# Order of indirect DMA issue on GpSimd in the flow stage of a graph network: gathers and scatters in groups of eight

### Which function is being tuned?

```python
def _mlp(h, W1, b1, W2, b2):
    h = jax.nn.relu(h @ W1 + b1)
    return h @ W2 + b2
past, future = edge_index[0], edge_index[1]          # src, dst
x_p, x_f = x[past], x[future]
flow_fwd = jnp.concatenate([x_f, x_p, edge_attr], axis=1)
flow_bwd = jnp.concatenate([x_p, x_f, edge_attr], axis=1)
flow_processed = _mlp(jnp.concatenate([flow_fwd, flow_bwd], axis=0), Wf1, bf1, Wf2, bf2)
dest = jnp.concatenate([future, past], axis=0)
flow_total = jax.ops.segment_sum(flow_processed, dest, num_segments=x.shape[0])
return _mlp(flow_total, Wn1, bn1, Wn2, bn2)
```

### Which lines change?

Before, GpSimd issued four gathers of chunk (i, 0), four scatters of (i-1, 1), four gathers of (i, 1), four scatters of (i, 0). After, it issues four gathers of (i, 0), four gathers of (i, 1), four scatters of (i-1, 0), four scatters of (i-1, 1). The last pair's scatters stand behind the loop. Every wait inside `gather` and `send` and every other engine's program stay as they are.

```diff
                     ).then_inc(gathered[u], 16)
-                if started(i) or u:
-                    send(*before(i, u))
+                if started(i) and u:
+                    send(i - 1, 0)
+                    send(i - 1, 1)
+
+            def send_last(i, u):
+                send(i, 0)
+                send(i, 1)
             for u in range(2):
                 nc.gpsimd.iota(spare[u][:, :], [[P, T]], base=E + CHS + u * CH, channel_multiplier=1,
                                allow_small_or_imprecise_dtypes=True).then_inc(spare_ready, 1)
             n = turns_of(pool, loops, 0, 2)
-            turns(pool, n, gather, send)
+            turns(pool, n, gather, send_last)
```

### Where does the old version spend its time?

How to read it: one execution, slowest core, us unless ns; L and a number is a source line. 1 busy time by engine, 2 the same in 40 slices (tenths; PEclk the granted TensorE clock), 3 DMA queues, 4 the chain that set the end, 5 groups by cost and what they waited for, 6 DMA issues and landing times. The chain is left out here.

```text
span 17299.9 us, 268904 instructions
## 1 busy us (share of the span) xinstructions
PE 10469.3 (61%) x47159; PEld 7882.5 (46%) x47159; DVE 8600.6 (50%) x25221; ACT 3262.1 (19%) x9988; POOL 12067.7 (70%) x12770
## 2 busy tenths in 40 slices
PE   4555555554455454545666666666666666666699
PEld 3444444444444444444344444444444444444498
DVE  5555555556555555555434333343433434434386
ACT  2222222222000000001122222222222222222211
POOL 6777777774777777775477777777777777777700
PEclk6666666666555555555688878788888888888798
DMA  2111111112111111111111111111111111111254
GB/s 41 16 16 16 16 15 15 15 15 72 15 15 15 15 15 15 15 15 11 38 43 43 43 43 43 43 43 43 43 43 43 43 43 43 43 43 43 43 154 120
DMA packets 1851894, 627.58 MB, mean 36 GB/s; under 512 B 1594120, under 2 KB 1694648, under 8 KB 1851066
## 3 DMA queue, kind: packets, MB, share of 16 engines
q0 software_dynamic: 401952, 415.22, 10.8%
q1 hardware_dynamic: 1448152, 211.95, 7.9%
q10 hardware_dynamic: 1762, 0.12, 0.0%
HBM read 510.07 MB, written 149.53 MB: 38 GB/s over the span
## 5 line engine op out<-in xcount | busy, mean ns | idle before, releaser
L969 PE MATMUL conv_agg<-conv_wx,conv_hot 128*128 128x193 f32 (+1 forms) x12544 | 3972.2, 492 | 3945.8 <-DVE conv_wx L909 3945.8
L969 PEld LDWEIGHTS conv_agg<-conv_wx,conv_hot 128*128 128x128 f32 x12544 | 3292.0, 309 | 4625.7 <-DVE conv_wx L909 3487.9
L1319 POOL DMA_INDIRECT backward_rows<-flow_bwd,flow_idx x3136 | 3081.3, 983 | 958.1 <-issue 955.6
L877 POOL DMA_INDIRECT conv_rows<-h_rows,conv_srci x3136 | 2961.8, 944 | 1046.8 <-issue 915.4
L1330 POOL DMA_INDIRECT flow_qp<-qp_rows,flow_srci x3136 | 3002.7, 958 | 962.7 <-issue 821.9
L877 POOL DMA_INDIRECT conv_rows<-in_x,conv_srci x3136 | 2965.4, 946 | 992.7 <-issue 939.1
L1485 PE MATMUL flow_hid_p<-flow_qp,ident 128*128 128x512 f32 x1568 | 1181.5, 844 | 1803.9 <-DMA flow_qp<-qp_rows,flow_srci 1801.5
L901 DVE TENSOR_TENSOR Z<-Z,conv_agg 64x193 f32 (+1 forms) x1568 | 518.7, 331 | 2813.4 <-PE conv_agg L969 2807.8
L909 DVE TENSOR_TENSOR conv_wx<-conv_rows,conv_wgt_p 128x768 f32<-128x768 f32 (+1 forms) x1568 | 1391.8, 888 | 495.1 <-DMA conv_rows<-h_rows,conv_srci 365.4
L1432 ACT ACTIVATE flow_hot_t<-flow_hot_p 128x512 f32<-128x512 f32 x784 | 468.2, 597 | 6053.1 <-PE flow_hot_p L1470 6053.1
L1461 PE MATMUL flow_sum_p<-flow_hot,flow_fwd 128*65 128x128 f32 x6272 | 1048.7, 321 | 826.9 <-ACT flow_fwd L1418 826.9
(11 more groups left out here) (281 smaller groups left out, 13401.1 us busy)
## 6 DMA issues: line engine op xcount, KB each, us to landing
bwd_rows<-backward_rows SPq DMA_DIRECT2D x436, 264.0 KB
conv_rows<-in_x,conv_srci POOLq DMA_INDIRECT x3136, 2.4
conv_rows<-h_rows,conv_srci POOLq DMA_INDIRECT x3136, 2.4
flow_qp<-qp_rows,flow_srci POOLq DMA_INDIRECT x3136
backward_rows<-flow_bwd,flow_idx POOLq DMA_INDIRECT x3136, 2.3
conv_srci<-edges_src SPq DMA_DIRECT2D x1568, 2.0 KB
conv_dsti<-edges_dst SPq DMA_DIRECT2D x1568, 2.0 KB
conv_ea<-edges_ea SPq DMA_DIRECT2D x1568, 6.0 KB
```

The lines of the kernel that those rows point to most:

```text
L877: pool.indirect_dma_start(out=rows[u][:, j, :], out_offset=None, in_=table[:, :], in_offset=bass.IndirectOffsetOnAxis(ap=srci[u][:, j:j + ...
L969: last = nc.tensor.matmul(agg[u][:, 0:W], hot[u][:, j, :], wx[u][:, j, :], start=(j == 0), stop=(j == T - 1))
L1319: pool.indirect_dma_start(out=bwd_dram[:, :], out_offset=bass.IndirectOffsetOnAxis(ap=idx[u][:, j:j + 1].bitcast(U32), axis=0), in_=bwd[u] ...
```

### How long did it take before?

| | before |
|---|---|
| time, median of 3 runs | 17291.46 us (17290.55 to 17291.96) |
| the profiled execution: time / span | 17301.81 us / 17299.9 us |
| POOL (GpSimd) busy | 12067.7 us (70% of the span) |
| PE (TensorE matmul) busy | 10469.3 us (61%) |
| DVE (VectorE) busy | 8600.6 us (50%) |
| ACT (ScalarE) busy | 3262.1 us (19%) |
| mean granted TensorE clock | 0.707 of full speed |
| gathers in the flow stage (L1330) | 3136, busy 3002.7 us |
| scatters in the flow stage (L1319) | 3136, busy 3081.3 us |

### What was expected?

GpSimd's issuing bounds the flow stage at 20.41 us before; after, a one-turn loop of waits takes 26.1 us a pair, 5.65 us more, times 392 pairs 2,210 us. Forecast 19,450 us, range 18,200 to 20,000 us.

### Faster or slower?

The edit cost 11.8% of the run time.

The changed kernel takes 19329.86 us (median of 4 runs, 19328.69 to 19331.54) against 17291.71 us before (median of 4 runs, 17290.55 to 17295.82): ratio 1.1177, 95% interval 1.1163 to 1.1190, 2,038 us slower. The difference lies in the flow stage. Between the first and the last gather of that stage there were 7,985 us before (8421.9 to 16407.2) and are 10,003 us now (8419.3 to 18421.9).

A forecast was written before the change was run, and what follows sets the result against it.

The forecast's parts named there:

- the ring: Flow stage, waits from VectorE to TensorE to GpSimd and back, closing in one turn: 26.1 us a pair, 5.65 us more.
- That GpSimd was the limit and the change could gain nothing by itself: Flow stage: sixteen indirect DMAs of about 1.27 us fill the 20.41 us turn; another order can't take less.
- The sum of the ring: Flow stage, one turn: issues, landing, VectorE, TensorE and semaphores together 26.1 us a pair.
- four gathers and four scatters: GpSimd's gathers of (i, 1) and scatters of (i-1, 0): half of 20.41 us, 10.2 us.
- landing: From the scatter's end at 12007.16 to 12008.42: 1.3 us.
- TensorE from rank to the end of `hidden`: TensorE's part of the loop, 12014.83 to 12025.18: 10.35 us, mostly at the low clock.
- semaphores: Two semaphores in the loop, about 0.4 us, an estimate.
- That TensorE would run at the low clock: TensorE idles some 5 us a turn before chunk (i, 1), hence the low clock; all low adds some 2 us.
- the case at the high clock: TensorE's part 7.0 us instead of 10.35, the loop 22.7 us, the time about 18,200 us.
- The prediction's strongest argument for no loss: VectorE's and TensorE's work overlaps the issues, loop under 20.4 us, time about 17,290 us; within 0.2% 0.04, faster 0.02.

### Why was the prediction right?

**The cause.** The change made a ring of waits close within one turn of the loop (chunks (i, 0) and (i, 1)), where it had taken two. VectorE writes the positions (`flow_idx`) of chunk (i, 0) only when the scatters of (i-1, 0) have landed, and goes on to chunk (i, 1) only then; TensorE needs VectorE for chunk (i, 1); the gathers of (i+1, 1) need TensorE, which must have read their buffer; and the scatters of (i, 0) now stand right behind those gathers. Before, the scatters behind them were those of (i+1, 0), and the same chain had two turns, 40.8 us. `hidden` of (i, 1) then ended at 12025.18, 12.9 us before the gathers of (i+1, 1):

```profile
12038.07 0.98 POOL L1330 DMA_INDIRECT flow_qp<-qp_rows,flow_srci  x1 [0.30 <-issue]
```

After the change the ring took 25.06 and 26.10 us in turn, where sixteen issues take 20.4 us, and 5.17 us in the mean times 392 turns are 2,027 of the 2,038 us lost. With VectorE's write of `flow_idx` moved behind its work on the next chunk's keys, and GpSimd's order left at eight and eight, the kernel took 17249.46 us: the whole loss was gone. That is the run that shows the cause.

**That GpSimd was the limit and the change could gain nothing by itself: held, but for 0.3%.** Before, GpSimd idled 0.31 us in the mean ahead of each gather and scatter of the stage, and sixteen of them took the whole turn of 20.4 us. The prediction took sixteen issues in another order to cost the same. They cost a little less: a gather behind a scatter took 0.98 us and one in the row of gathers 0.94, a scatter behind a gather 1.00 and later ones 0.97. In the kernel with the ring cut the issues of the stage sum to 45 us less than before (2979.3 + 3059.4 against 3002.7 + 3081.3 us), and it was 44 us faster than the kernel before (17249.46 against 17293.48 us, measured beside it; ratio 0.9972, 0.9962 to 0.9983). With gathers and scatters in fours, as before, the issues were back at 2998.4 + 3079.2 us and the time at 17289.74. In the changed kernel this gain is there too, under a loss some 45 times as large.

**The sum of the ring: 26.1 us predicted, 26.10 measured in one turn, 25.06 in the next.** The prediction added up what lies between one write of `flow_idx` and the next in the same buffer. The terms, predicted and measured: four gathers and four scatters 10.2 and 9.82 us (the prediction took half of a turn and with it one gap of 0.30 too many); landing 1.3 and 1.25; VectorE 3.8 and 3.81; TensorE from rank to the end of `hidden` 10.35 and 10.38; semaphores 0.4 and 0.84. The first and the last err in opposite directions and cancel. The term that was mis-sized is TensorE's in every other turn: it took 9.31 us there, because the clock came back earlier in the chunk. The eight `flow_pq_win` matmuls took 1.87 us in the longer turn and 1.05 in the shorter. The prediction had one duration for all turns. Its terms, 26.05 us together, against 25.58 measured in the mean are 184 us over 392 turns. So its sum gave 17,290 + 2,210 = 19,500 us, 170 too many; the forecast of 19,450 us lies 50 us under this sum, for no reason given, and so only 120 us above the measured time.

That 10.35 us met the 10.38 of the longer turn is partly luck. It was read in the kernel before from the start of a weight load at 12014.83, 0.85 us ahead of the first rank matmul, while TensorE still worked on the chunk before. From the matmul to the end of `hidden`, as the 10.38 us are counted, it was 9.50 us, and in that stretch too the clock was back for the `flow_pq_win` matmuls:

```profile
12015.68 0.53 PE L583 MATMUL flow_rank_p<-flow_hot_s,lower_b 128*128 128x392 bf16 x1
...
12023.21 1.12 PE L1482 MATMUL flow_hid_p<-flow_pq_win,flow_hot_t 128*128 128x128 f32 x8
```

**That TensorE would run at the low clock: right, from an idle time that was put too small.** The prediction took the low clock because of some 5 us of idle time ahead of TensorE's work on chunk (i, 1); it was 9.47 us, since TensorE is through with chunk (i, 0) long before VectorE comes with (i, 1). The Trainium skill, TensorE: Matmul & The Clock Gate, Part 1, says that TensorE's clock depends on how busy it has been and is 1.2 or 2.4 GHz; the trace agrees, with eight equal matmuls in 1.96 us behind the idle time at a granted clock of 0.50 and in 1.08 us a chunk later at 1.00. With fourteen extra matmuls of 384 columns, whose output nobody reads, in the idle time the clock stayed at 2.4 GHz, TensorE's part fell from 10.38 to 6.96 us, the turn to 22.71 us and the time to 18237.98 us. The prediction had put the case at the high clock at 22.7 us and 18,200 us. Its 7.0 us for TensorE, read from a weight load as well, have 6.58 from the first matmul, so that it too fits 6.96 partly by luck. Of the 2,038 us about 1,100 are thus the low clock inside the ring (19329.86 - 18237.98 is 1,092; the kernel before took 17321.57 us beside the latter run, and by the ratios 1.1177 and 1.0530 it is 1,120). The other 900 or so are the ring itself: (22.71 - 20.41) x 392 is 902.

**The prediction's strongest argument for no loss, that the overlap of VectorE's and TensorE's work with the issues would keep the ring under 20.4 us: it didn't.** With gathers and scatters in fours and each scatter a chunk later than before the change there is no loss: 17289.74 us, as before (ratio 0.9996, 0.9986 to 1.0006). So it is not the lateness of a scatter that costs. In fours the scatters right behind the gathers of (i+1, 1) are those of (i, 1), not of (i, 0), and the ring again has two turns; `hidden` ended 8.4 us before the gathers that need it.

**A second wait for the same scatters was not the cause.** ScalarE waits for them ahead of its relu too. With that wait moved behind the relu that TensorE needs, the kernel took 19328.98 us, no change: ScalarE came there 6.6 us after they had landed.

**Where the landing is read.** The Trainium skill, Perfetto Trace Analysis, DMA Instruction — SWDGE (GPSIMD), says that the end of such an instruction in the profile is the end of making its descriptors, not of moving the data. The trace agrees: the last scatter's row ends at 12028.02 and the wait for it at 12029.27, 1.25 us later. Who adds up a ring from the instructions' ends alone loses that term.

What stays open is why the clock returns earlier in every other turn, so that TensorE's part is about a microsecond shorter; no run here shows it.

### What carries over to other kernels?

When an in-order queue is the limit and its items are reordered, its own sum says only what can hardly be beaten (the new order made it 45 us shorter here); follow each item to the wait it satisfies, back to the item of the queue that depends on it, add up all that lies between, with the queue's items that stand inside, and count in how many turns of the loop the chain comes back to its start: here 26.1 us had room in two turns and not in one. A wait in the middle of another engine's in-order program (here VectorE's write of positions) holds back all that stands behind it, and moving it behind the next piece of work that doesn't need it can cut the ring. Price TensorE's part of such a ring at the clock that it will have behind its idle time, and read the clock on the chain and not as a mean: a mean of 0.83 instead of 0.73, with ten extra matmuls in the idle time, changed nothing (19332.71 us), while a high clock in the ring was worth 1,092 us.

### What did the runs show of the hardware?

GpSimd's issue of an indirect DMA depends a little on the one before it. In rows of eight the first gather took 0.98 us, the second 0.96 and the later ones 0.94 to 0.95; the first scatter 1.00, the second 0.98 and the later ones 0.97. Over 6272 issues half as many switches between gathers and scatters were worth 45 us.

TensorE's clock fell in an idle time of 3.02 us behind 6.61 us of uninterrupted extra matmuls, from a granted 1.00 during them to 0.50 behind it, and stayed up when fourteen extra matmuls, 9.19 us, reached to the next chunk's work. In the changed kernel, to fill this idle time of 9.47 us but for 3.02 us was worth nothing, and to fill all of it 1,092 us.
